# Up projections of the first layer's experts with the weights stationary

**Profiler page.** How to read it: one execution, slowest core, us unless ns; L and a number is a source line. 1 busy time by engine, 2 the same in 40 slices (tenths; PEclk the granted TensorE clock), 3 DMA queues, 4 the chain that set the end, 5 groups by cost and what they waited for, 6 DMA issues and landing times. The chain is left out here.

```text
span 1776.2 us, 29586 instructions
## 1 busy us (share of the span) xinstructions
PE 1304.4 (73%) x9162; PEld 710.9 (40%) x9162; DVE 1205.1 (68%) x2860; ACT 773.1 (44%) x1818; POOL 510.1 (29%) x431
## 2 busy tenths in 40 slices
PE   2357881398666556638758968759999999998997
PEld 2135650234522222412218822225555555555433
DVE  4677879442499999797754577677666666666433
ACT  0015551022433233238852378716666666666232
POOL 0545558130266666305640045610000000000000
PEclk9999995599899899868979988869999999999998
DMA  5252101103621220054224422111001010000100
GB/s 182 58 174 96 30 19 40 37 23 101 200 83 71 71 82 29 10 173 91 68 76 115 132 60 51 39 41 30 25 16 28 16 28 20 20 25 17 42 0 24
DMA packets 105244, 108.49 MB, mean 61 GB/s; under 512 B 16007, under 2 KB 85159, under 8 KB 104423
## 3 DMA queue, kind: packets, MB, share of 16 engines
q1 hardware_dynamic: 97991, 92.76, 17.1%
q0 software_dynamic: 7168, 14.69, 2.8%
HBM read 67.42 MB, written 31.59 MB: 56 GB/s over the span
## 5 line engine op out<-in xcount | busy, mean ns | idle before, releaser
L898 DVE TENSOR_REDUCE negmax<-ps 128x1 f32<-128x1024 f32 (+7 forms) x256 | 184.2, 750 | 64.3 <-PE ps L821 36.5
L864 ACT ACTIVATE probs<-ps,negmax 128x1024 f32<-128x1024 f32 (+7 forms) x256 | 187.7, 739 | 39.6 <-DVE negmax L898 39.2
L1966 ACT ACTIVATE probs<-masked,negmax 128x256 f32<-128x256 f32 (+1 forms) x256 | 143.9, 562 | 135.2 <-DVE negmax L2032 130.1
L1543 POOL TENSOR_TENSOR drive<-du,b_spread 128x1024 f32<-128x1024 f32 x64 | 150.4, 2354 | 144.5 <-DMA b_spread<-b_rows 77.3
L1493 PE MATMUL ps<-read,ident 128*128 128x512 f32 x256 | 127.8, 622 | 49.0 <-DVE read L1569 49.0
L821 PE MATMUL ps<-Q,K 128*128 128x512 bf16 (+3 forms) x384 | 119.3, 368 | 55.7 <-ACT probs L864 41.0
L1565 DVE TENSOR_TENSOR_SCAN state<-ps,drive 128x1024 f32<-128x1024 f32 x64 | 146.3, 2286 | 5.5 <-POOL drive L1543 5.5
L1894 PE MATMUL ps<-ident,probs 128*128 128x128 f32 x640 | 121.2, 287 | 31.0 <-ACT farT L1974 30.5
L1528 ACT ACTIVATE ps<-delta,A 128x1024 f32<-128x1024 f32 x64 | 71.6, 1118 | 164.0 <-DVE state L1565 164.0
L961 POOL MEMSET combT<- 128x2048 bf16 x1 | 1.8, 1805 | 457.2 <-POOLq L1774 457.2
L2032 DVE CUSTOM_DVE_ANT_0 masked<-ps,mask 128x256 f32<-128x256 f32 (+1 forms) x256 | 121.9, 476 | 1.1 <-PE ps L1881 1.1
(11 more groups left out here) (356 smaller groups left out, 2795.3 us busy)
## 6 DMA issues: line engine op xcount, KB each, us to landing
b_spread<-b_rows SPq DMA_DIRECT2D x32, 512.0 KB, 3.5
dispatch<-zero_rows SPq DMA_DIRECT2D x17, 512.0 KB, 7.7
xb<-dispatch SPq DMA_DIRECT2D x34, 256.0 KB, 3.2
results<-yo SPq DMA_DIRECT2D x34, 256.0 KB, 2.4
w<-in_L_w SPq DMA_DIRECT2D x32, 256.0 KB, 3.7
VR<-V SPq DMA_DIRECT2D x256, 32.0 KB, 1.9
qk_parts<-parts SPq DMA_DIRECT2D x8, 384.0 KB, 4.2
Q<-qk_parts SPq DMA_DIRECT2D x48, 64.0 KB
```

Source lines behind the costliest of these rows:

```text
L864: nc.scalar.activation(probs[:, u % PR, jt * P:T], src, ACT.Exp, bias=negmax[:, u % PR:u % PR + 1], accum_out=total[:, u % PR:u % PR + 1]) ...
L898: nc.vector.tensor_reduce(negmax[:, u % PR:u % PR + 1], src, AX.X, ALU.max, negate=True).then_inc(mx, 1)
L1543: nc.gpsimd.tensor_tensor(drive[:, n % 2, k, :], t.du[:, k, b * T:(b + 1) * T], bsp[:, n % RING, :], ALU.mult).then_inc(drived, 1)
L1966: nc.scalar.activation(probs[qt % 2][h][:, 0:m], masked[h][:, 0:m], ACT.Exp, bias=negmax[:, u:u + 1], scale=-1.0, accum_out=total[:, u:u + ...
```

**Timings so far.**

- time, median of 3: 1786.06 us (1785.15 to 1786.19)
- the profiled execution: 1778.03 us, its span 1776.2 us
- granted TensorE clock, mean: 0.918
- TensorE busy (matmul): 1304.4 us, 73%
- VectorE busy: 1205.1 us, 68%
- ScalarE busy: 773.1 us, 44%
- GpSimd busy: 510.1 us, 29%

**Computes.**

```python
x = x + _L0_attn_ref(xn, ...) + _L0_ffn_ref(xn, ...)

def _L0_ffn_ref(x, Ws, bs, Wg, Wu, Wd):
    D, F, E, K = (128, 344, 8, 2)
    xt = x.reshape(-1, d)
    logits = xt @ Ws + bs
    topk_w, topk_idx = jax.lax.top_k(logits, K)
    topk_w = jax.nn.softmax(topk_w, axis=-1)
    combine = jnp.sum(jax.nn.one_hot(topk_idx, E, dtype=xt.dtype) * topk_w[..., None], axis=1)
    g = jnp.einsum('td,edf->tef', xt, Wg)
    u = jnp.einsum('td,edf->tef', xt, Wu)
    h = jax.nn.silu(g) * u
    y = jnp.einsum('tef,efd->ted', h, Wd)
    out = jnp.einsum('ted,te->td', y, combine)
    return out.reshape(b, n, d)
```

**Patch.** The weights of a block's expert become the stationary side and the turned rows the moving side, three matmuls of 128 hidden units for each of gate and up, so that the product comes out with the hidden units on the partitions, as the down projection wants it. The three transposes and ScalarE's copy of them are left out. ScalarE reads the owners too and copies the block's 2 x 344 weight columns into a buffer of 2 x 384 (the end is zero), two blocks ahead. The gate projections alternate between two PSUM banks, so that of block n+1 waits for the product of block n-1 only; the up projection has one bank still. Silu and product are 384 columns wide.

```diff
--- before.py
+++ after.py
@@ -2394,7 +2394,7 @@
 
     s = open_scope(nc, g)
     ps = g.ps
-    GB, UB, XT, AT, YB = 0, 1, 2, 3, 4
+    GB, UB, XT, YB = (0, 3), 1, 2, 4
     FT = -(-hidden // P)
     WIDE = FT * P
     size = lambda j: min(P, hidden - j * P)
@@ -2408,21 +2408,20 @@
         mix = head_mixing(nc, g, s, mixing, FIRST, LAST)
         xb = s.sb("xb", [P, SLOTS, 4, D])
         xT = s.sb("xT", [P, 2, 4 * P])
-        act_g = s.sb("act_g", [P, 2, hidden])
+        act_g = s.sb("act_g", [P, 2, WIDE])
         a = s.sb("a", [P, 2, WIDE])
-        aT = s.sb("aT", [P, 2, WIDE])
+        wn = s.sb("w_block", [P, 2, 2, WIDE])
         yo = s.sb("yo", [P, 2, 4, D])
         zero_rows = s.sb("zero_rows", [P, FILL])
         zeroed, cleared = s.sem("me_zeroed"), s.sem("me_next_table_cleared")
         xl = [s.sem(f"me_rows_loaded{e}") for e in range(SLOTS)]
-        acleared = s.sem("me_hidden_cleared")
+        wcleared = s.sem("me_weights_end_cleared")
+        wcopied = s.sem("me_weights_copied")
         turned = s.sem("me_rows_turned")
         tcopied = s.sem("me_rows_turned_copied")
         up = s.sem("me_up")
         silud = s.sem("me_silu")
         ad = s.sem("me_hidden")
-        aturned = s.sem("me_hidden_turned")
-        acopied = s.sem("me_hidden_turned_copied")
         down = s.sem("me_down")
         ycopied = s.sem("me_out_copied")
         ystored = [s.sem(f"me_out_stored{e}") for e in range(2)]
@@ -2457,7 +2456,7 @@
 
         @block.gpsimd
         def _(pool):
-            nc.gpsimd.memset(a[:, :, hidden:WIDE], 0.0).then_inc(acleared, 1)
+            nc.gpsimd.memset(wn[:, :, :, hidden:WIDE], 0.0).then_inc(wcleared, 1)
 
             for n in range(MOVES):
                 tile, k = n // TOP, n % TOP
@@ -2498,29 +2497,25 @@
             def up_proj(n):
                 q, k = n // 4, n % 4
                 pe.wait_ge(tcopied, q + 1)
-                if n:
-                    pe.wait_ge(ad, n)
-                e = owners[q][k]
-                rowsT = xT[:, q % 2, k * P:(k + 1) * P]
-                nc.tensor.matmul(ps[:, GB, 0:hidden], rowsT, w[:, 0, bass.ds(e * hidden, hidden)], start=True, stop=True).then_inc(up, 1)
-                nc.tensor.matmul(ps[:, UB, 0:hidden], rowsT, w[:, 1, bass.ds(e * hidden, hidden)], start=True, stop=True).then_inc(up, 1)
-
-            def turn_hidden(n):
-                pe.wait_ge(ad, n + 1)
-                if n:
-                    pe.wait_ge(acopied, n)
-                for j in range(FT):
-                    mm = nc.tensor.transpose(ps[:, AT, j * P:(j + 1) * P], a[:, n % 2, j * P:(j + 1) * P], g.ident[:])
-                mm.then_inc(aturned, 1)
+                pe.wait_ge(wcopied, n + 1)
+                if n >= 2:
+                    pe.wait_ge(ad, n - 1)
+                for m, bank in enumerate((GB[n % 2], UB)):
+                    if m and n:
+                        pe.wait_ge(ad, n)
+                    for j in range(FT):
+                        mm = nc.tensor.matmul(ps[:, bank, j * P:(j + 1) * P], wn[:, n % 2, m, j * P:(j + 1) * P], xT[:, q % 2, k * P:(k + 1) * P],
+                                              start=True, stop=True)
+                    mm.then_inc(up, 1)
 
             def down_proj(n):
                 q, k = n // 4, n % 4
-                pe.wait_ge(acopied, n + 1)
+                pe.wait_ge(ad, n + 1)
                 if k == 0 and q:
                     pe.wait_ge(ycopied, q)
                 e = owners[q][k]
                 for j in range(FT):
-                    mm = nc.tensor.matmul(ps[:, YB, k * P:(k + 1) * P], aT[0:size(j), n % 2, j * P:(j + 1) * P],
+                    mm = nc.tensor.matmul(ps[:, YB, k * P:(k + 1) * P], a[0:size(j), n % 2, j * P:(j + 1) * P],
                                           wd[0:size(j), j, bass.ds(e, 1), :].rearrange("h a d -> h (a d)"),
                                           start=(j == 0), stop=(j == FT - 1))
                 mm.then_inc(down, 1)
@@ -2528,11 +2523,10 @@
             def work(n):
                 q, k = n // 4, n % 4
                 if n == 0:
-                    pe.wait_ge(acleared, 1)
+                    pe.wait_ge(wcleared, 1)
                     load_owners(0)
                     turn_rows(0)
                     up_proj(0)
-                turn_hidden(n)
                 if n + 1 < blocks:
                     up_proj(n + 1)
                 down_proj(n)
@@ -2565,20 +2559,36 @@
 
         @block.scalar
         def _(act):
+            owners = {}
+
+            def load_owners(q):
+                owners[q] = nc.values_load_multi_w_load_instructions(r.owner[0:1, 4 * q:4 * q + 4], engines=[mybir.EngineType.Activation],
+                                                                     min_val=0, max_val=experts - 1)[1]
+
+            def copy_weights(n):
+                if n % 4 == 0:
+                    load_owners(n // 4)
+                if n >= 2:
+                    act.wait_ge(up, 2 * n - 2)
+                e = owners[n // 4][n % 4]
+                nc.scalar.copy(wn[:, n % 2, :, 0:hidden], w[:, :, bass.ds(e * hidden, hidden)]).then_inc(wcopied, 1)
+
             def silu(n):
                 act.wait_ge(up, 2 * n + 1)
                 if n >= 2:
                     act.wait_ge(ad, n - 1)
-                nc.scalar.activation(act_g[:, n % 2, :], ps[:, GB, 0:hidden], ACT.Silu).then_inc(silud, 1)
+                nc.scalar.activation(act_g[:, n % 2, :], ps[:, GB[n % 2], 0:WIDE], ACT.Silu).then_inc(silud, 1)
 
             def work(n):
                 q, k = n // 4, n % 4
                 if n == 0:
+                    act.wait_ge(wcleared, 1)
+                    act.wait_ge(wloaded[0], 16 * wloaded[1])
+                    copy_weights(0)
+                    copy_weights(1)
                     silu(0)
-                act.wait_ge(aturned, n + 1)
-                if n >= 2:
-                    act.wait_ge(down, n - 1)
-                nc.scalar.copy(aT[:, n % 2, :], ps[:, AT, 0:WIDE]).then_inc(acopied, 1)
+                if n + 2 < blocks:
+                    copy_weights(n + 2)
                 if n + 1 < blocks:
                     silu(n + 1)
                 if k == 3:
@@ -2614,11 +2624,9 @@
             def multiply(n):
                 dve.wait_ge(up, 2 * n + 2)
                 dve.wait_ge(silud, n + 1)
-                if n == 0:
-                    dve.wait_ge(acleared, 1)
                 if n >= 2:
-                    dve.wait_ge(aturned, n - 1)
-                nc.vector.tensor_tensor(a[:, n % 2, 0:hidden], act_g[:, n % 2, :], ps[:, UB, 0:hidden], ALU.mult).then_inc(ad, 1)
+                    dve.wait_ge(down, n - 1)
+                nc.vector.tensor_tensor(a[:, n % 2, :], act_g[:, n % 2, :], ps[:, UB, 0:WIDE], ALU.mult).then_inc(ad, 1)
 
             def copy_rows(q):
                 dve.wait_ge(turned, q + 1)
```

**After the run.** Change in run time: -0.83%.

| | before | after |
|---|---|---|
| time, median | 1785.61 us (1782.75 to 1786.19, 4 runs) | 1769.9 us (1766.96 to 1773.13, 4 runs) |
| ratio | | 0.9917, 95% interval 0.9896 to 0.9937 |
| profiled execution, its span | 1778.03 us, 1776.2 us | 1773.13 us, 1771.3 us |
| first to last down projection, start to start | 142.3 us | 129.7 us |
| TensorE busy / VectorE busy | 1304.4 / 1205.1 us | 1302.0 / 1206.0 us |

A forecast was written before the change was run, and what follows sets the result against it. No engine is full in the expert blocks; VectorE carries the longest chain and its waits ahead of the products cost time. Waits saved 16 us, minus 1.7 for the wider product and 4 for ScalarE: 10 us less, 1776 us, range 1767 to 1787.

The forecast's parts named there:

- 16 us of the 28.7 go: Expert blocks: of VectorE's 28.7 us idle ahead of the products, 16 us vanish without transposes and with the gate projection ahead.
- 1.2 us at each of nine thin places: Where mixing has little work between two products, VectorE's 1.54 us wait shrinks by about 1.2 us, nine times.
- The 5 us counted on elsewhere: The fifth block of four tiles and smaller waits of VectorE were to bring another 5 us.
- I take back 4 us: ScalarE's wider copy (0.25 us more a block, in silu's way) and ten stalls by owner reads cost 4 us together.
- The wider product, 1.7 us: VectorE's product is 384 wide instead of 344: 0.04 us more each, 1.7 us over 40 blocks.
- TensorE can't shrink a tile below about 14.3 us: Expert blocks: TensorE gains nothing and, busy 13.7 of 16 us a tile, keeps a tile at about 14.3 us or more.
- The other side: Weight loads bind projections, ScalarE's copy and silu become the longest chain; nine tiles grow 0.5 us each: 1790 us; slower 0.12.

**Why the prediction was right, and where its terms were off.**

The forecast was 1776 us (1767 to 1787), faster; the kernel took 1769.9 us, faster, inside the range. The path was the one named: no engine full, VectorE the longest, its waits between the blocks the price. The sum (16 - 1.7 - 4 = 10 us less) had two wrong sizes and one missing term, and that it came near is in part luck: the largest term was twice too big, and a gain that it didn't have and a cost that it had too high made up for it.

**The main cause.** The expert blocks take 129.7 us instead of 142.3 because VectorE stands less between them: its idle time ahead of the products and ahead of the copy of the turned rows fell from 40.0 to 27.0 us, while the products themselves took 1.6 us more. Three things shorten the waits, each measured by an edit. With one gate bank instead of two, so that the gate projection waits for the last product like the up projection, the blocks took 134.8 us: the second bank is worth 5 us, 3.7 of them in 22 blocks in which TensorE had its full clock in both kernels. With three unread transposes a block put back, those 22 blocks took 71.9 us (between the products) and 71.3 us (ahead of the gate matmuls, where nothing waits for a product) instead of 69.0: what their leaving brings, 2 to 3 us there, is mostly TensorE's time and not a shorter chain. And 3.6 us come from a side effect, below. The edits were made to different kernels, and the stretches of half clock lie differently in each, so their sum is a rough account of the 12.6 us and need not close.

**"16 us of the 28.7 go."** Too much: VectorE's idle time ahead of the products fell by 7.6 us, to 21.1. The sum counted on 1.2 us at each of nine thin places, where the mixing has little work between two products, because the up matmuls would start right behind the product. There the wait fell from 1.54 to 0.63 us, not to 0.3, since TensorE works in order and does the mixing's projection and the gate projection first. The nine waits came to 13.3 us before and 7.3 after, 6 us and not 11; 2.2 of the 7.3 are a single one at 150.43 us, ahead of which TensorE had half its clock (with all but the first two weight copies left out it was still 2.1 us). The 5 us counted on elsewhere were 1.6. Where the silu stands behind the exp and the load of its own table on ScalarE, the wait even grew: 1.3, 1.3 and 1.9 us became 1.6, 1.6 and 2.2, and without the weight copy in that line 0.9, 0.9 and 1.6.

**The missing term: owner reads.** VectorE's idle time ahead of the copy of the turned rows fell from 11.3 to 5.9 us, which the prediction didn't have. TensorE's queue reads the expert numbers ("owners") of the next four blocks, a load of 0.34 us and four register operations of 0.15 us (the kernel before; shortest, median, longest in ns, then the starts):

```profile
...
L2487 PEldq FUSED_REGOPS  x40: 146/148/165, 103.7 to 245.5; - x40
...
L2487 PEldq TENSOR_LOAD <-owner_row x10: 336/339/927, 103.1 to 244.2; - x10
```

Before, TensorE got to these only after the down projection, whose start had waited for ScalarE's copy of the turned product. Too little was queued behind them, and the array stood. Now the down projection waits for the product alone, which the up projection before it has waited for already, and the reads pass while its matmuls run. In order of time, before and then after:

```profile
...
127.59 0.83 PE L2523 MATMUL ps<-w_down,aT 128*128 x6
...
129.50 0.63 PE L2495 MATMUL ps<-ident,xb 128*128 128x128 f32 x4 [1.07 <-issue]
...
130.16 0.69 DVE L2627 COPY xT<-ps 128x512 f32<-128x512 f32 x1 [1.86 <-PE ps L2495]
```

```profile
...
125.87 0.83 PE L2518 MATMUL ps<-w_down,a 128*128 x6
...
126.66 0.63 PE L2494 MATMUL ps<-ident,xb 128*128 128x128 f32 x4
...
127.33 0.69 DVE L2635 COPY xT<-ps 128x512 f32<-128x512 f32 x1 [0.27 <-PE ps L2494]
```

From the start of the down projection to that of the turned rows it is 1.91 us before and 0.79 after, with the same 0.83 us of work in between. The kernel before with nothing changed but the reads moved ahead of the down projection waited 6.5 us for the turned rows instead of 11.3, and was 3.6 us faster in the blocks and 4 us as a whole (ratio 0.9977, 0.9960 to 0.9994). The Trainium skill, "Advanced Engine Details and Errata", section "Sequencer and Instruction Queues", says that engine instructions are pushed into a queue where they wait, 64 deep for TensorE, while a control instruction starts to execute in the sequencer's microcode. The trace agrees that reads pass under queued matmuls, 1.1 us at this place; no run here shows the depth.

**"I take back 4 us" for ScalarE's copy and owner reads.** With all but the first two copies and reads left out the blocks took 128.3 us, 1.4 to 1.8 us less, and the program no less than can be told. The copy's size was right: 762 ns, where 730 had been estimated. By the Trainium skill, "ScalarE: Activation LUTs", section "What ACT_TABLE_LOAD costs", an activation with immediate scale and bias takes 186 ns and 0.833 ns an element; an estimate by it is 759 ns for 688, and the trace agrees with 762. ScalarE is two blocks ahead with the copies and idle for 22.0 us ahead of its silus, so most of the copies' 30.4 us is off the path.

**The wider product, 1.7 us.** Right: 507 ns became 548, 1.6 us for 40.

**"TensorE can't shrink a tile below about 14.3 us."** The work was priced well (twelve passes take 1.5 to 1.6 us at full clock), and the mean tile takes 129.7 / 9 = 14.4 us, but the floor isn't one: from the thin place at 182.78 us to the next at 196.07 it is 13.3 us. That TensorE's work counts, though VectorE is the longest, was right. At the thin place TensorE works without a gap, and three more transposes a block, put where nothing waits for a product, made 22 blocks at full clock 2.3 us longer. By the whole stage they seem free (130.0 us), but only because TensorE's clock, at half for 6.8 and 3.4 us of the changed kernel's stage, didn't fall in that run.

**The other side, weight loads that bind the projections and ScalarE's chain becoming the longest (1790 us),** did not come: six loads and matmuls of the up projection run at the pace of the down projection, and without ScalarE's copies the blocks were hardly shorter.

**What stays open.** The whole program gained 16 us by the medians of both measurements, the stage 12.6 and 12.2, and 1.4 of those are lost again before the second layer starts (last down projection to that layer's first residual add, 66.3 us before, 67.7 after). With one gate bank the program's gain was 1 us (ratio 0.9994, 0.9978 to 1.0009) though the blocks were 7.5 us shorter. How much of the stage the stretches of half clock cost in each kernel, and what brings them on, was not tried; the changed kernel had 10 us of them in its stage, the kernel before 7, so they don't make the gain. Between the last scan and the third layer's attention 80.6 to 88.0 us pass in the eight traces, with code that is the same in all; that hides a few us in any single comparison, and whether some of it depends on when the stage ends was not tried.

**What to carry to other kernels.**

Where engines share the work and none is full, count what stands between two uses of the busiest one: a second buffer that let six of twelve passes run ahead of the wait was worth 5 us of 135. At a place where the other engine works without a gap, moving its work off the chain hides nothing: three transposes a block cost 2.3 us of 69 ahead of the wait and 2.9 behind it, in one trace each. Before an edit is called free, compare the granted clock of the two traces stretch by stretch, and compare times where it is the same; here a clock that didn't fall hid 2 to 3 us. Look at the order of register reads too: here a read of an index belonged behind enough queued matmuls that wait for nothing, and an "issue" gap ahead of the same line, time after time, was its mark. Judge a change of 1% by its stage as well as by the program's time, because what follows can scatter by as much as the effect.

**What the runs showed of the hardware.**

Reading four indices took TensorE's queue about 1 us (0.34 us for the load, 0.15 us for each of four register operations), as long as eight passes of 128 columns at full clock, and taking nine such reads from where nothing covered them made the blocks 3.6 us shorter. Weight loads of float32 with 128 columns hide as well behind matmuls of 128 moving columns as was seen in the down projection: twelve passes took 1.50 to 1.60 us at a granted clock of 1.00, against 0.83 us for six. At 0.50 twelve took 2.77 us, and in the expert blocks such stretches of half clock lasted 3.4 or 6.8 us; one of them lengthened a wait of VectorE from 0.3 to 2.2 us.
